# Transposed rows stored once and split by their reader, and two stage joints without store waits

## What was changed

- The transposed normalised rows are stored once, as f32 (`nT` in place of `nT_hi` and `nT_lo`). `feed_forward` loads them and splits them itself, once per block: ScalarE copies the high half, VectorE subtracts. There are two buffers for the loaded rows and one for the halves.
- Attention and the output projection end without waiting for their last stores. The readers of the stored tensors wait for the stores.
- The first block of the output projection goes chunk by chunk: the weight and the rows are split in quarters, and TensorE starts on each quarter for all four banks.
- `x1` has two buffers. The first input of `feed_forward` is loaded and split at the end of the output projection.
- The 13 small weights are loaded after block 1 of the output projection, W1 at its end; the second half of W_dec, W2 and the layer-norm weights are loaded in `feed_forward`. The weight pieces come earlier.
- In `feed_forward` GpSimd does the router's power ahead of the addition to the residual rows.

```diff
@@ attend, ScalarE, at the end
                 store_block(NG - 1, QB - 1)
-                for i in range(2):
-                    act.wait_ge(a_stored[i], 16 * NG * QB // 2)
...
@@ project_output, SyncE
+                    if isinstance(b, int) and b == QB - 1:
+
+                        hold(sp, x1_ready, 4 * (QB - 1), passed)
+                        load_first(sp)
                     hold(sp, x1_ready, 4 * (b + 1), passed)
...
-                    hold(sp, t_lo_ready, DC * (b + 1), passed)
-                    sp.dma_start(xT_hi[:, cols].rearrange("(c p) n -> p c n", p=P), as_f32(t_hi[:, :, :])).then_inc(t_stored, 16)
-                    sp.dma_start(xT_lo[:, cols].rearrange("(c p) n -> p c n", p=P), as_f32(t_lo[:, :, :])).then_inc(t_stored, 16)
+                    hold(sp, n_ready, DC * (b + 1), passed)
+                    sp.dma_start(nT[:, cols].rearrange("(c p) n -> p c n", p=P), n_sb[:, :, :]).then_inc(n_stored, 16)
+                    if isinstance(b, int) and b in (0, 1):
+                        load_piece(b + 1)
+                    if isinstance(b, int) and b == 1:
+                        load_small(sp)
                     if isinstance(b, int) and b == QB - 2:
-                        load_piece(3)
-
-                        hold(sp, a_lo_ready, DC * QB, passed)
-                        hold(sp, t_stored, 32 * (QB - 2), passed)
-                        load_behind(sp)
+                        hold(sp, w_lo_ready, DC + len(later_weights), passed)
+                        load_hidden(sp)
...
-                hold(sp, x1_stored, 16 * QB, passed)
-                hold(sp, t_stored, 32 * QB, passed)
...
@@ project_output, ScalarE
+                        if isinstance(b, int) and b == 0:
+                            act.activation(wo[:, c], raw[:, c], ACT.Copy).then_inc(w_hi_ready, 1)
                         act.activation(a_hi[:, u, c], a_in[u][:, c], ACT.Copy).then_inc(a_hi_ready, 1)
...
+                    if isinstance(b, int) and b == QB - 1:
+                        high_first(act)
                     for c in range(DC):
                         act.wait_ge(t_done, DC * b + c + 1)
-                        act.activation(t_hi[:, c], tbank[c][:, :], ACT.Copy).then_inc(t_hi_ready, 1)
+                        act.activation(n_sb[:, c], tbank[c][:, :], ACT.Copy).then_inc(n_ready, 1)
...
@@ project_output, VectorE
-                    for c in range(DC):
-                        dve.wait_ge(t_hi_ready, DC * b + c + 1)
-                        dve.tensor_tensor(t_lo[:, c], tbank[c][:, :], as_f32(t_hi[:, c]), ALU.subtract).then_inc(t_lo_ready, 1)
+                    if isinstance(b, int) and b == QB - 1:
+                        low_first(dve)
...
@@ project_output, TensorE
                 def project(b, u, before):
+                    if isinstance(b, int) and b == 0:
+                        for c in range(DC):
+                            pe.wait_ge(w_lo_ready, c + 1)
+                            pe.wait_ge(a_lo_ready, c + 1)
+                            for n in range(4):
+                                product(b, u, n, c)
+                        return
...
-                    reach(pe, t_lo_ready, DC * b)
+                    reach(pe, n_ready, DC * b)
...
@@ feed_forward, SyncE, at the start
+                sp.dma_start(w2[:, :, :], w["W2"].rearrange("e (c p) m -> p (e c) m", p=P)).then_inc(late_loaded, 16)
+                sp.dma_start(xb[:, :, :], w["W_dec"][FH // 2:FH, :].rearrange("(c p) n -> p c n", p=P)).then_inc(last_loaded, 16)
+                sp.dma_start(lng_all[:, :], w["ln_g"].partition_broadcast(P)).then_inc(late_loaded, 16)
+                sp.dma_start(lnb_all[:, :], w["ln_b"].partition_broadcast(P)).then_inc(late_loaded, 16)
...
@@ feed_forward, GpSimd
+                    pool.wait_ge(dist_ready, b + 1)
+                    pool.tensor_tensor(expd[:, :, :], base_e[:, :, :], logits[:, :, :], ALU.pow).then_inc(expd_ready, 1)
                     pool.wait_ge(x1_loaded, 16 * (b + 1))
...
-                    pool.wait_ge(dist_ready, b + 1)
-                    pool.tensor_tensor(expd[:, :, :], base_e[:, :, :], logits[:, :, :], ALU.pow).then_inc(expd_ready, 1)
...
@@ feed_forward, ScalarE, in each block
                             if k == FC - 1:
+                                if not last:
+                                    act.wait_ge(x_loaded[1 - u], 16 * (before + u + 1))
+                                    for c in range(DC):
+                                        act.activation(x_hi[:, c], x_f[1 - u][:, c], ACT.Copy).then_inc(x_hi_ready, 1)
...
+                act.wait_ge(w1_loaded, 32)
+                act.activation(w1_hi, hT[:, :, :], ACT.Copy).then_inc(w1_hi_ready, 1)
                 for m in range(AHEAD):
...
-                act.wait_ge(w1_loaded, 32)
-                act.activation(w1_hi, hT[:, :, :], ACT.Copy).then_inc(w1_hi_ready, 1)
+                act.wait_ge(last_loaded, 16)
+                act.activation(wd_hi[:, LAST, :], xb[:, :, :], ACT.Copy).then_inc(last_ready, 1)
...
@@ feed_forward, VectorE, in each block
+                    for c in range(0 if last else DC):
+                        dve.wait_ge(x_hi_ready, DC * (b + 1) + c + 1)
+                        dve.tensor_tensor(x_lo[:, c], x_f[1 - u][:, c], as_f32(x_hi[:, c]), ALU.subtract).then_inc(x_lo_ready, 1)
...
@@ feed_forward, TensorE
                     for c in range(DC):
+                        if m == 0:
+                            pe.wait_ge(x_lo_ready, DC * block + c + 1)
...
@@ decoder_layer
+        def load_small(sp):
+            loads = [(be_col[:, :], a["b_enc"]), (b1_col[:, :], a["b1"]), (b2_col[:, :], a["b2"]), (bc_col[:, :], a["b_c2s"]),
+                     (ws[:, :, 0, :], a["W_s2c"].rearrange("(c p) m -> p c m", p=P)),
...
+            for dst, src in loads:
+                sp.dma_start(dst, src).then_inc(small_loaded, 16)
+
+        def load_hidden(sp):
+            w1 = a["W1"].rearrange("(p k) m n -> k m p n", k=2)
+            for k in range(2):
+                sp.dma_start(raw[k * M:(k + 1) * M, :, :], w1[k]).then_inc(w1_loaded, 16)
```

More of the change, by code:

```diff
@@ L1220, in project_output @@
         rstd = t.sb("o_rstd", [P, 2, 4])
[L1221 removed]
+        n_sb = t.sb("n_sb", [P, DC, BLK])
+        x1 = t.sb("x1", [P, 2, 4, D])
         bank, tbank = t.banks(4, "o_job_bank"), t.banks(4, "o_tbank")
[L1224 removed]
         bias_loaded, piece_loaded = t.sem("o_bias_loaded"), t.sem("piece_loaded")
@@ L1255, in blocks @@
             behind(QB - 1, 1, PAIRS)
-        PIECE_AFTER = (0, 1, QB - 2, QB - 1)
+        PIECE_AFTER = (0, 1, QB - 2)
         assert len(later_weights) == len(PIECE_AFTER)
@@ L1267, in load_piece @@
                 def load_piece(n):
-                    hold(sp, w_lo_ready, n + 1, passed)
+                    hold(sp, w_lo_ready, DC + n, passed)
                     stage, src, _, _ = later_weights[n]
@@ L1276, in store, with store_n @@
                     rows = bass.ds(b * BLK, BLK)
+                    if isinstance(b, int) and b == QB - 1:
+                        hold(sp, x1_ready, 4 * (QB - 1), passed)
+                        load_first(sp)
                     hold(sp, x1_ready, 4 * (b + 1), passed)
[L1278 to L1282, removed]
+                    sp.dma_start(x1_dram[rows, :].rearrange("(t p) n -> p t n", p=P), x1[:, u]).then_inc(x1_stored[u], 16)
+                def store_n(b, u, before):
                     cols = bass.ds(b * BLK, BLK)
-                    hold(sp, t_lo_ready, DC * (b + 1), passed)
-                    sp.dma_start(xT_hi[:, cols].rearrange("(c p) n -> p c n", p=P), as_f32(t_hi[:, :, :])).then_inc(t_stored, 16)
-                    sp.dma_start(xT_lo[:, cols].rearrange("(c p) n -> p c n", p=P), as_f32(t_lo[:, :, :])).then_inc(t_stored, 16)
+                    hold(sp, n_ready, DC * (b + 1), passed)
[4 more added lines that the diff above has]
+                        load_small(sp)
                     if isinstance(b, int) and b == QB - 2:
-                        load_piece(3)
-                        hold(sp, a_lo_ready, DC * QB, passed)
-                        hold(sp, t_stored, 32 * (QB - 2), passed)
-                        load_behind(sp)
+                        hold(sp, w_lo_ready, DC + len(later_weights), passed)
+                        load_hidden(sp)
                 def load(b, u, before):
                     cols = bass.ds(b * BLK, BLK)
+                    if isinstance(b, int) and b >= QB - 2:
+                        hold(sp, a_stored[u], 16 * NG * QB // 2, passed)
                     if not isinstance(b, int) or b > 1:
@@ L1302, in load @@
                         sp.dma_start(x_in[u][:, :, :], x[cols, :].rearrange("(t p) n -> p t n", p=P)).then_inc(x_loaded[u], 16)
-                    if isinstance(b, int) and b == 2:
+                    if isinstance(b, int) and b == 1:
                         load_piece(0)
-                blocks(sp, load, store, store_t)
```

(139 more changed lines are left out.)

43 lines of the change are left out of this document (18 added, 25 removed).

## The computation

```python
x = x + xattn(ctx_1024, layernorm(x))             # ... @ Wo.T + bo is the output projection
n = layernorm(x)                                  # 4096 x 512
s = sigmoid(n @ W_enc + b_enc)                    # encode, 4096 x 1024
cont = s @ W_s2c + b_s2c                          # 4096 x 64
probs = softmax(cont @ Wr + br)                   # router; the best 2 of 8 experts, renormalised: gate
y = relu(cont @ W1[e] + b1[e]) @ W2[e] + b2[e]    # for every expert e
moe = sigmoid((sum over e of y * gate) @ W_c2s + b_c2s)
x = x + layernorm(moe @ W_dec + b_dec) * ln_g + ln_b
```

## Baseline

| what | us |
|---|---|
| median of 3 runs | 3131.68 |
| the profiled execution, its own time | 3131.92 |
| its span in the profile | 3130.3 |
| TensorE busy | 2912.8 (93%) |
| VectorE busy | 1804.5 (58%) |
| GpSimd busy | 1592.3 (51%) |
| ScalarE busy | 1514.0 (48%) |
| last matmul group of attention starts at | 2163.81 |
| first matmul of the output projection at | 2180.94 |
| first matmul of the feed-forward part at | 2340.08 |

### Its profile

One profiled execution on the slowest core, in us unless ns is written; L12 is line 12 of the kernel. 1 busy time (PEld: TensorE's weight loads), 2 busy tenths in 40 slices (PEclk: granted clock), 3 DMA queues, 4 the chain that ended last, 5 costly groups with the idle time before them and its releaser, 6 DMA issues. The chain is left out here.

```text
span 3130.3 us, 42918 instructions
## 1 busy us (share of the span) xinstructions
PE 2912.8 (93%) x15944; PEld 1704.6 (54%) x15944; DVE 1804.5 (58%) x3438; ACT 1514.0 (48%) x2860; POOL 1592.3 (51%) x662
## 2 busy tenths in 40 slices
PE   7978699999999999999999999996858999999996
PEld 6866355555455554455554555532644665555653
DVE  3455588885578875578864888820541333233333
ACT  2122256666656666556666566664224333433332
POOL 0000147789677789567898578897631110111110
PEclk9988699999999999999999999997979999999998
DMA  5557534457835559444568344464883110111000
GB/s 192 191 161 241 120 96 120 111 124 166 174 108 118 124 120 201 128 110 121 123 134 188 110 111 114 112 162 91 297 287 99 54 54 1 54 55 54 27 28 14
DMA packets 142343, 383.03 MB, mean 122 GB/s; under 512 B 12193, under 2 KB 29089, under 8 KB 120641
## 3 DMA queue, kind: packets, MB, share of 16 engines
q0 software_dynamic: 26512, 184.83, 24.5%
q1 hardware_dynamic: 109328, 185.30, 20.4%
q10 hardware_dynamic: 6304, 10.26, 1.0%
HBM read 122.98 MB, written 79.17 MB: 65 GB/s over the span
## 5 line engine op out<-in xcount | busy, mean ns | idle before, releaser
L1010 ACT ACTIVATE pT<-s_bank 128x512 f32<-128x512 f32 (+5 forms) x2176 | 1084.8, 578 | 699.4 <-PE s_bank L1170 499.1
L1029 DVE TENSOR_REDUCE row_max<-m_bank 128x1 f32<-128x512 f32 (+4 forms) x2240 | 1251.2, 624 | 281.8 <-PE m_bank L1123 160.8
L949 POOL TENSOR_TENSOR part_sum<-part_sum,pT 128x2048 f32<-128x2048 f32 x236 | 1113.9, 4720 | 84.7 <-ACT pT L1010 76.3
L1170 PE MATMUL s_bank<-q_sb,k_sb 104*128 104x512 f32 (+3 forms) x2176 | 845.5, 412 | 42.4 <-DMA q_sb<-q_sb 27.6
L1123 PE MATMUL m_bank<-k_sb,q_sb 96*128 96x512 f32 (+4 forms) x2240 | 850.4, 411 | 19.6 <-POOL max_terms L921 7.9
L1123 PEld LDWEIGHTS m_bank<-k_sb,q_sb 96*128 96x128 f32 x2240 | 430.9, 196 | 232.8 <-DVE row_max L1029 148.2
L1170 PEld LDWEIGHTS s_bank<-q_sb,k_sb 104*128 104x128 f32 x2176 | 412.2, 192 | 227.4 <-ACT pT L1010 117.4
L1187 PE MATMUL o_bank<-pT,v_sb 128*32 128x512 f32 (+5 forms) x4352 | 502.6, 579 | 0.0
L1565 POOL TENSOR_TENSOR f_var_eps<-f_mean_var,eps 128x4 f32<-128x4 f32 x8 | 1.6, 203 | 566.7 <-DVE f_mean_var L1725 566.7
L949 POOL TENSOR_TENSOR part_sum<-pT 128x2048 f32<-128x2048 f32 x28 | 127.7, 4561 | 249.4 <-ACT pT L1010 205.8
L1187 PEld LDWEIGHTS o_bank<-pT,v_sb 128*32 128x32 f32 (+1 forms) x4352 | 113.5, 110 | 230.7 <-ACT pT L1010 116.8
(11 more groups left out here) (187 smaller groups left out, 3383.9 us busy)
## 6 DMA issues: line engine op xcount, KB each, us to landing
moved_sum<-pT POOLq DMA_DIRECT2D x168, 1024.0 KB, 7.1
q_sb<-qT_hi SPq DMA_DIRECT2D x64, 256.0 KB, 5.0
k_sb<-kT_hi SPq DMA_DIRECT2D x48, 256.0 KB, 8.7
x_in<-in_x SPq DMA_DIRECT2D x8, 1024.0 KB, 9.4
qT_hi<-q_hi SPq DMA_DIRECT2D x8, 1024.0 KB, 4.3
qT_lo<-q_lo SPq DMA_DIRECT2D x8, 1024.0 KB, 7.4
q_sb<-qT_lo SPq DMA_DIRECT2D x32, 256.0 KB, 4.7
aT<-o_sb ACTq DMA_DIRECT2D x32, 256.0 KB, 5.7
```

The costliest lines, as they stand in the source:

```text
L949: pool.tensor_tensor(total, pT[:, slot(S - 1), :, q0:] if j and kt == 1 else total, pT[:, slot(S), :, q0:], ALU.add).then_inc(pool_added, 1)
L1010: act.activation(pT[0:rows, slot(S), h, q0:], s_bank[(HG * S + h) % S_RING][0:rows, q0:], ACT.Exp, scale=SCALE).then_inc(exp_done, 1)
L1029: dve.tensor_reduce(row_max[:, j % 2, r, h, c:c + 1], m_bank[p % M_BANKS][:, 0:n], AX_X, ALU.max).then_inc(unit_max, 1)
L1170: mm = pe.matmul(out[:, q0:], k_sb[0:R_END, h, at:at + P], q_sb[j % QBUFS][0:R_END, h, q0:], start=True, stop=kt < 4 * j)
```

## On the chip

About level: a run takes 0.34% less time than it did.

The kernel with the change takes 3119.41 us (median of 13 runs, 3115.55 to 3131.45), the kernel before 3131.68 us beside it (13 runs). The ratio is 0.9966, with a 95% interval of 0.9955 to 0.9978: faster by about 12 us, where 41 had been forecast. The profiled execution spans 3120.9 us, 9.4 less than the one before; it is a single execution of 3122.49 us, so stretches of a profile and medians of runs agree only to some microseconds.

A forecast was written before the change was run, and what follows sets the result against it. The prediction took TensorE to bound the kernel nearly everywhere except at the two rebuilt joints. It summed 7 + 16 + 10 + 6 + 2 = 41 us saved, giving 3091 us, range 3073 to 3107.

The forecast's parts named there:

- First joint: Where attention ends and the output projection starts: no store wait and chunked splits, less late draining, net 7 us saved.
- the late draining of four banks: First joint: four banks come due together after the chunked start and VectorE drains them late, a loss of 2 us.
- the 3.4 us: First joint: ScalarE's wait for the last attention store, about 3.4 us, was to go.
- the work of the chunks: First joint: TensorE starts after a quarter of the splits, estimated to save 6 us more.
- Second joint: From output projection to first FFN encode: 16 of 18.7 us back, plus 10 of 10.6 us from the full ring.
- the full ring: Second joint: TensorE's 10.6 us wait because ScalarE has not yet seen the small weights; 10 us were to go.
- The projection between the joints: Six TensorE waits of 19.8 us; one of five 1 MB transfers per block goes, small loads come in: 6 us saved.
- the small loads' hold-up: Mid-projection: small loads hold SyncE's queue some 30 us; with split stalls, all gains are eaten, 3142 us; slower given 0.04.
- The split in every block: FFN: ScalarE's four copies just fit its idle time after the last sigmoid, so nothing is lost.
- GpSimd's new order: FFN: moving the router's power ahead of GpSimd's additions gives perhaps 2 us.

## Looking back

### Why the prediction was wrong

The direction was right, the size was not: 41 us were forecast (3091 us, range 3073 to 3107), and 12 came (3119.41 us, ratio 0.9966). The main cause is the order of SyncE's DMA program in the output projection. The change put weight pieces, which wait until VectorE has emptied their staging buffer, and then 13 small loads ahead of the input rows of blocks 3 and 4. SyncE stood 20.0 us at the pieces and 8.8 us at issuing the small loads, and TensorE waited 10.5 and 17.6 us for these blocks. With all these loads one step later in SyncE's program (its loop written out for that), and nothing else altered, the kernel took 3097.08 us.

- **First joint, 7 us forecast: right in size, wrong in one term.** TensorE's first wait fell from 16.1 to 9.6 us, and the late draining of four banks cost 1 us more than before (a wait of 1.9 against 0.9 us). But the 3.4 us that were to come from not waiting for attention's last store did not: ScalarE resumed 3.7 us after issuing that store before, and 3.8 us after. What fills that time was not tested. The gain lies behind it: from ScalarE's first copy to the first matmul are 2.6 us instead of 9.2. That is read as the work of the chunks; no run took them out alone.
- **Second joint, 16 and 10 us forecast: right at the joint.** TensorE's wait before the first encode fell from 18.7 to 4.0 us. From the last transposes but one to the first encode the kernel now takes 13.6 us instead of 30.9, 17.3 less, and the wait of 10.6 us on the full ring is gone, though another wait took most of that back (last point).
- **The projection between the joints, a gain of 6 us forecast: this is the step that failed.** It counted transfers: one of five 1 MB transfers per block goes, so the waits shrink. The stretch instead grew by 15.2 us, from 128.3 to 143.4 us, with the DMA engines less busy (0.68 against 0.76): 12.2 us more of standing still, and 3.0 us more of TensorE's busy time at a lower granted clock (0.85 against 0.91). The count itself was short, too: with one more piece, the small loads and the first input of the feed-forward part moved into the stretch, 32.8 MB went through it instead of 34.6 (GB/s times length), 5% less and not a fifth. With the loads in a better order the same 32.8 MB passed in 119.7 us, 8.6 less than before; that fewer transfers gave these 8.6 us is not shown, since the second buffer for `x1` and the subtraction that VectorE no longer makes are in that kernel as well. The prediction had the small loads' hold-up as its way to the other side, put some 30 us on their issue and gave it little chance; the issue took 8.8 us, and the small loads alone are the lesser part. With only them moved the kernel took 3119.76 us, no different in time, and the waits before blocks 3 and 4 were still 10.4 and 10.1 us. The pieces, whose wait the prediction did not look at, were the larger part by difference; no run moved them alone. In the trace they feed on themselves: late rows for block 3 hold up GpSimd and then VectorE, whose subtraction of the piece comes late, which keeps SyncE waiting for the next piece; this chain was read, not tested by itself.
- **The split in every block, no cost forecast: right.** From the last sigmoid to the copy that follows ScalarE took 2.66 us against 2.58, and VectorE's first step of the router came 7.06 us after that sigmoid against 7.07.
- **GpSimd's new order, a gain of 2 us forecast: wrong in sign.** TensorE's waits for the gates grew from 5.8 to 13.7 us, and so the 10.6 us saved on the ring left only 1.5 us in the feed-forward part. The power did start earlier (0.7 us after the router's first step, and 2.8 us with the old order put back), but the four additions behind it now run beside VectorE's small steps, four of which take 0.83 to 1.20 us instead of 0.19; in the old order one step is stretched, to 1.23 us in a block read. With the old order put back alone these waits were 7.0 us, the feed-forward part took 781.0 us instead of 788.7, and the kernel 3115.69 us (by the timed runs alone, an interval that overlaps that of the change).

With the loads one step later and GpSimd's additions first again, the kernel took 3091.39 us. That this is the forecast figure is partly luck: it contains no gain of 2 us from GpSimd's order, and 8.7 us from the projection instead of 6 (119.6 us against 128.3).

### What to carry to other kernels

A queue that issues in program order, as SyncE's did here, makes a load as late as the slowest wait ahead of it. Before a load is put into a stage that has slack in bandwidth, read which loads of the next blocks stand behind it, and whose work its own wait hangs on: "moved off the critical path" holds only if nothing critical comes after it in the same queue. And an instruction moved out of one engine's way may land in another's: look at what runs beside it at its new place, above all with VectorE and GpSimd.

### What the runs showed of the hardware

VectorE's steps on 128x32 tensors took 0.19 us each, and 0.83 to 1.20 us where they had two SBUF tensors as input and GpSimd was adding 128x512 tensors at the same time. The stretched ones end with GpSimd's additions: four additions in 4.99 us from 2469.98, taken as equal, end at 2471.23, 2472.48, 2473.73 and 2474.97, and the four steps end at 2471.30, 2472.55, 2473.78 and 2475.02, each within 0.1 us behind one. Reductions with one input ran through in 0.19 us. With GpSimd's additions put first again, these four steps took 0.19 us, and an earlier one with two SBUF inputs, which then fell beside the additions, took 1.23 us. Beside the same additions a step with one of its two inputs in PSUM took 0.19 us.

The Trainium skill's page "SBUF — State Buffer", section "Who interferes with whom", says that a VectorE instruction with two SBUF inputs contends with a GpSimd instruction that reads SBUF, that the ports which the two engines share are an exclusive lock, and that `tensor_reduce` never contends on this chip. The trace agrees in all three, with 0.83 to 1.20 us for the first kind, each ending just behind an addition, and 0.19 us for the reductions.
